# Sharing out the 180 edge-weight scatters of the build stage over the later stages of a four-layer graph network

## The chip, the cores and the metric

One kernel runs on one core of a Trainium2 chip. The metric is the device time of one execution in microseconds; lower is better. A core has TensorE (PE, matmuls and transposes), VectorE (DVE), ScalarE (ACT), GpSimd (POOL), a sync engine (SP) that starts transfers, and 16 DMA engines that all queues share.

## The reference, cut to what matters

Four graph layers run one after the other over 6250 nodes of 128 features and 206250 edges. Each takes a normalised copy `h` of the features and adds its result to `x`.

```python
h = relu(layernorm(x)); x = x + L0(h, Wq, Wk, Wv, Wo, edge_index)      # attention over the edges
h = relu(layernorm(x)); x = x + L1(h, edge_attr_128, src, dst, W1, b1, W2, b2)
h = relu(layernorm(x)); x = x + L2(h, edge_index, eps, w1, ..., beta2)  # two batch norms
h = relu(layernorm(x)); x = x + L3(h, edge_index, edge_weight)

def L3(x, edge_index, edge_weight):
    msg = x[edge_index[0]] * edge_weight[:, None]
    return segment_sum(msg, edge_index[1], num_segments=x.shape[0])
```

Only the last layer uses `edge_weight`.

## The kernel before, in words

The kernel turns the sparse edge list into dense 128 by 128 tiles, so that the sums over edges become matmuls. There are 49 row tiles (`HI`), each 49 x 128 columns wide. Two dense arrays are built in device memory: `edge_counts` (how many edges go from node to node, used by layers 0 to 2) and `dense_weights` (the sum of the edge weights for each pair of nodes, used by layer 3 alone).

`dense_weights` is made by GpSimd. `zero_weights` (line 89) clears it tile by tile. Then 1612 indirect DMAs (`ROW`), one for each column of the 128 x 1612 edge layout, add 128 edge weights each at 128 computed places. `scatter_weights` (line 395) issues them; the dictionary `SHARES` (line 54) says how many each stage issues. Four semaphores `c.landed` are used in turn, and scatter n waits until scatter n-4 has landed.

The stages run in a fixed order: setup, count, n0 (normalise), t0 (transposes), a small combine stage, q (a projection), attention, a general attention fallback, a0, v, o, b0 (transposes and projections), n1, h1 (split into bf16 parts), dense_in ("in"), a general fallback, a1, p1, p2, b1, n2, h2, dense_out ("out"), a fallback, a2, p3, bn1, p4, bn2, b2, n3, dense_weighted, a fallback and the store. Names in quotes or such as n0 and bn1 are the keys of `SHARES`. The fallbacks run one round and add zero for this input. "build" is the share of the count stage.

Each stage is an `nc.Block`: every engine gets its own instruction list, and at the end all engines meet at a barrier (`nc.all_engine_barrier` in `semaphores`, line 65) before any of them goes on. So a stage ends when its slowest engine ends, GpSimd included. In the count stage (`count_stage`, line 471) GpSimd gathers edge blocks, makes constants, issues the 50 clearing transfers and waits for them, and only then issues its 180 scatters. Meanwhile VectorE makes one-hot rows, TensorE multiplies them, ScalarE copies the counts out and SP stores them. In all other stages that have a share, the scatters are all that GpSimd does, and nothing in the stage waits for them.

The scatters are needed in `dense_weighted_stage` (line 407). Its `load` waits on SP and ScalarE for all of `c.landed` before the first weight tile is read:

```python
for k in range(PIECES):
    eng.wait_ge(c.landed[k], 16 * PER_PIECE)
```

Of the kernel before, what the change touches and what calls it, by code (L numbers as in the profile page):

```python
# [50 lines left out]
ROW_W = 8192  # L51
ZERO_COLS = HI * P // 8
ZEROS_AT_ONCE = 3
SHARES = {"build": 180, "n0": 14, "t0": 4, "q": 5, "attention": 643, "a0": 4, "v": 5, "o": 5, "b0": 4, "n1": 14, "h1": 8,
          "in": 390, "a1": 4, "p1": 5, "p2": 5, "b1": 4, "n2": 14, "h2": 8, "out": 240, "a2": 4, "p3": 5, "bn1": 12, "p4": 5,
          "bn2": 12, "b2": 4, "n3": 14}
assert sum(SHARES.values()) == ROW


# [335 lines left out]
def scatter_weights(nc, c, pool, stage):  # L395

    names = list(SHARES)
    first = sum(SHARES[k] for k in names[:names.index(stage)])
    for n in range(first, first + SHARES[stage]):
        j = n // PIECES + PER_PIECE * (n % PIECES)  # L400
# [1186 lines left out]
```

How the kernel before makes its waits and increments, by code:

```python
            @block.gpsimd  # L132
            def _(pool):
                nc.gpsimd.memset(src_rows[96:P, EDGES - whole:], 0).then_inc(pads_set, 1)
                nc.gpsimd.memset(dst_rows[96:P, EDGES - whole:], FAR_NODE).then_inc(pads_set, 1)
                nc.gpsimd.memset(c.weight[96:P, EDGES - whole:], 0.0).then_inc(pads_set, 1)
                pool.wait_ge(pads_set, 3)
                nc.gpsimd.memset(pad, FAR_NODE * 8192).then_inc(pad_made, 1)
                pool.wait_ge(pad_made, 1)
                nc.gpsimd.iota(edge_i, [[BLOCK, BLOCKS]], base=0, channel_multiplier=0).then_inc(constants_made, 1)
                nc.gpsimd.iota(part_i, [[1, 1]], base=0, channel_multiplier=1).then_inc(constants_made, 1)
                nc.gpsimd.iota(edge_col_i, [[BLOCK * QUARTER, 4]], base=0,
                               channel_multiplier=BLOCK).then_inc(constants_made, 1)
                pool.wait_ge(constants_made, 3)
                nc.gpsimd.memset(ones_h, 1.0).then_inc(constants_made, 1)
                for m in (c.ident, c.before):
                    nc.gpsimd.memset(m[:, :], 0.0).then_inc(masks_cleared, 1)
                nc.gpsimd.memset(c.ones[:, :], 1.0).then_inc(masks_cleared, 1)
                pool.wait_ge(masks_cleared, 3)
                nc.gpsimd.affine_select(out=c.ident[:, :], in_=c.ident[:, :], compare_op=ALU.not_equal, fill=1.0,
                                        base=0, pattern=[[-1, P]], channel_multiplier=1).then_inc(masks_made, 1)
```

## Time and profile before

| | |
|---|---|
| median of 3 runs | 4741.62 us (4739.67 to 4746.57) |
| profiled execution, its own time | 4743.46 us |
| its span, first to last instruction | 4741.7 us |
| mean granted TensorE clock | 0.905 of 2.4 GHz |
| PE busy | 3689.5 us (78%) |
| DVE busy | 2265.8 us (48%) |
| ACT busy | 1142.6 us (24%) |
| POOL busy | 2620.0 us (55%), of it 2527.7 us in 1612 scatters |

All times below are microseconds from the start of the span. In a timeline row the numbers are start and duration, then engine, line, operation, tensor written and read, and in brackets how long the engine had been idle and what released it. "issue" means that nothing visible held it back. A name with q behind it (DVEq, SPq) is an engine's instruction queue: at a stage's end such a releaser is another engine's part in the barrier. A share such as POOL 55% is an average over stages with different limits, so the stages are read one by one.

### The profile page before, as it was taken

To read this page: it belongs to the slowest core of one execution; us is meant where nothing else is said; L and a number is where in the kernel's file an instruction comes from. 1 tells how busy PE (TensorE), PEld (TensorE's weight loads), DVE (VectorE), ACT (ScalarE), POOL (GpSimd) and SP (SyncE) were. 2 spreads that over 40 slices of the span, in tenths; PEclk is the share of its full clock that TensorE was granted. 3 is DMA by queue.
4 is the path that set the end of the run, shared out by engine and by line. 5 is a ranking of instruction groups with operands and counts; after the bars stand their busy time and mean duration, and the time that the engine had idled before them with its cause. 6 is when DMAs were issued, how large, how long until landed. Compare 5 with 4: busy or idle time off the path is not lost. (4 is left out here: it accounts for less than half of the span.)

```text
span 4741.7 us, 65780 instructions
## 1 busy us (share of the span) xinstructions
PE 3689.5 (78%) x25023; PEld 2827.1 (60%) x25023; DVE 2265.8 (48%) x6910; ACT 1142.6 (24%) x1394; POOL 2620.0 (55%) x1712
## 2 busy tenths in 40 slices
PE   4777740027999999999953999999738897289997
PEld 3555530014777777777742878788524453189997
DVE  7999970034666666666635656555441102400000
ACT  2555530014545555455513000000120000200000
POOL 2000148867887878788316888788378884600000
PEclk8999975558999999999976999999879998689998
DMA  7999952239676776767633999999459996277774
GB/s 283 406 407 403 401 174 0 0 62 200 116 134 113 130 121 119 132 112 133 118 102 79 254 246 250 252 244 253 99 86 167 166 167 111 24 320 293 292 296 165
DMA packets 1212083, 881.10 MB, mean 186 GB/s; under 512 B 870135, under 2 KB 1156570, under 8 KB 1186427
## 3 DMA queue, kind: packets, MB, share of 16 engines
q1 hardware_dynamic: 696098, 507.18, 38.3%
q0 software_dynamic: 259984, 163.39, 19.8%
q10 hardware_dynamic: 255688, 206.33, 14.1%
q8 instruction: 201, 3.29, 0.3%
q14 instruction: 112, 0.91, 0.1%
HBM read 445.68 MB, written 273.68 MB: 152 GB/s over the span
## 5 line engine op out<-in xcount | busy, mean ns | idle before, releaser
L403 POOL DMA_INDIRECT dense_weights<-edge_w,place x1612 | 2527.7, 1568 | 716.6 <-issue 438.1
L1201 DVE TENSOR_TENSOR arena<-ps,arena 128x512 f32<-128x512 f32 (+1 forms) x637 | 420.5, 660 | 474.2 <-PE ps L1110 471.5
L1100 PE MATMUL ps<-arena 128*128 128x512 f32 (+1 forms) x1274 | 613.3, 571 | 38.0 <-DVE maxima L1183 36.8
L1121 PE MATMUL ps<-arena 128*128 128x129 f32 x4802 | 632.6, 275 | 0.3 <-DVE arena L1201 0.3
L441 PE MATMUL ps<-arena 128*128 128x128 f32 x4802 | 538.7, 276 | 58.9 <-DMA arena<-dense_weights 58.9
L1121 PEld LDWEIGHTS ps<-arena 128*128 128x128 f32 x4802 | 582.4, 191 | 1.6 <-issue 0.5
L441 PEld LDWEIGHTS ps<-arena 128*128 128x128 f32 x4802 | 538.5, 193 | 59.1 <-DMA arena<-dense_weights 59.1
L679 PE MATMUL ps<-arena 128*128 128x294 f16 (+5 forms) x2744 | 442.6, 299 | 152.9 <-DVE arena L613 151.6
L841 DVE TENSOR_SCALAR arena<-node_numbers,feature_keys 128x128 f32<-128x128 f32 x1764 | 395.2, 317 | 253.7 <-PE ps L815 247.4
L887 PE MATMUL ps<-arena 128*128 128x384 bf16 x2401 | 425.8, 333 | 115.7 <-DMA arena<-edge_counts 89.6
L679 PEld LDWEIGHTS ps<-arena 128*128 128x128 f16 x2744 | 316.9, 144 | 278.3 <-issue 131.1
L1110 PEld LDWEIGHTS ps<-ident,arena 128*128 128x128 f32 x2401 | 298.6, 141 | 279.8 <-issue 261.0
L613 DVE TENSOR_SCALAR arena<-arena 128x392 f16<-128x392 f16 (+3 forms) x1960 | 460.1, 311 | 0.0
L1165 ACT ACTIVATE arena<-arena,shift 128x512 f32<-128x512 f32 (+1 forms) x637 | 393.1, 683 | 254.3 <-DVE shift L1190 254.3
L808 PE MATMUL ps<-arena 128*128 128x384 bf16 x2401 | 400.3, 327 | 69.6 <-DMA arena<-edge_counts 69.6
L1183 DVE CUSTOM_DVE_ANT_0 arena<-ps,arena 128x512 f32<-128x512 f32 (+1 forms) x637 | 413.6, 650 | 58.0 <-ACT arena L1153 54.2
L887 PEld LDWEIGHTS ps<-arena 128*128 128x128 f16 x2401 | 227.1, 99 | 314.2 <-DMA arena<-edge_counts 140.2
L1153 ACT ACTIVATE arena<-arena,far_col 128x1536 bf16<-128x1536 f16 x196 | 311.2, 1590 | 416.4 <-DMA arena<-edge_counts 383.0
L815 PEld LDWEIGHTS ps<-arena 128*128 128x128 f32 x3528 | 400.3, 192 | 3.2
L815 PE MATMUL ps<-arena 128*128 128x128 f32 x3528 | 401.8, 275 | 0.0
L714 ACT ACTIVATE arena<-ps 128x784 f16<-128x784 f32 x392 | 322.9, 824 | 271.6 <-PE ps L679 268.8
L320 PE MATMUL ps<-ident,arena 128*128 128x128 f32 x350 | 61.3, 331 | 416.7 <-PEq L75 412.6
(245 smaller groups left out, 1982.7 us busy)
## 6 DMA issues: line engine op xcount, KB each, us to landing
dense_weights<-arena POOLq DMA_DIRECT2D x49, 3136.0 KB, 36.8
arena<-edge_counts SPq DMA_DIRECT2D x98, 1568.0 KB
arena<-in_edge_attr_dram ACTq DMA_DIRECT2D x196, 576.0 KB
arena<-dense_weights SPq DMA_DIRECT2D x25, 3136.0 KB
edge_counts<-arena SPq DMA_DIRECT2D x49, 1568.0 KB, 11.1
arena<-dense_weights ACTq DMA_DIRECT2D x24, 3136.0 KB
dense_weights<-edge_w,place POOLq DMA_INDIRECT x1612
h_table<-arena SPq DMA_DIRECT2D x16, 640.0 KB
```

Source lines behind the costliest of these rows:

```text
L403: nc.gpsimd.indirect_dma_start(c.dense_weights[:, :], bass.IndirectOffsetOnAxis(ap=c.place[:, j:j + 1], axis=0), c.weight[:, j:j + 1], Non ...
L441: last = nc.tensor.matmul(c.psum[t % 2][:, 0:D], ring[t % depth][:, h * P:(h + 1) * P], rows3[:, h, :], start=(h == 0), stop=(h == HI - 1))
L613: nc.vector.tensor_scalar(hot[n % HOT][:, 0:HI * WIDTH[k]], pattern[:, start_of[k]:start_of[k + 1]], hi_keys[:, q, k, b:b + 1], None, ALU. ...
L679: last = nc.tensor.matmul(banks[b % 3][:, d0:d1, 0:HI], low, spread[:, d0 - FIRST_D[k]:d1 - FIRST_D[k], :], start=(k == opens[e]), stop=(k ...
L808: last = nc.tensor.matmul(dense[:, 0:3 * D], count_tiles[t % 2][:, h, :], c.h_parts[:, h, :, :], start=(h == 0), stop=(h == HI - 1))
L815: last = nc.tensor.matmul(feats[:, 0:D], hots[m % HOT_F], loads[k // part][:, k % part, :], start=(k == 0), stop=(k == FEATURE_SLOTS - 1)) ...
L841: nc.vector.tensor_scalar(hots[m % HOT_F], c.node_f[:, :], c.feature_keys[:, col:col + 1], None, ALU.is_equal).then_inc(hot_ready, 1)
L887: last = nc.tensor.matmul(c.psum[k % 8][:, 0:3 * D], ring[n % depth][:, q, :], c.h_parts[:, t, :, :], start=(t == 0), stop=(t == HI - 1))
L1100: nc.tensor.matmul(ps_score[n % 3][:, 0:m * P], queries[:, t * P:(t + 1) * P], c.ht[:, a * P:(a + m) * P], start=True, stop=True).then_inc ...
L1121: last = nc.tensor.matmul(ps_sum[t % 2][:, 0:D + 1], turned[n % 4][:, q, :], h_rows[:, a + q, :], start=(a + q == 0), stop=(a + q == HI - 1))
L1183: nc.vector.tensor_tensor_reduce(out=score[:, a * P:(a + m) * P], in0=ps_score[n % 3][:, 0:m * P], in1=c.mask_tiles[t % 2][:, a:a + m, :]. ...
L1201: nc.vector.tensor_tensor(turned[n % 4][:, 0:m, :], ps_turn[n % 3][:, 0:m * P].rearrange("p (h d) -> p h d", d=P), c.count_tiles[t % 2][:, ...
```

## The change

The number of scatters per stage changes; their sum stays 1612, their order and data stay the same. No other line changes.

```diff
-SHARES = {"build": 180, "n0": 14, "t0": 4, "q": 5, "attention": 643, "a0": 4, "v": 5, "o": 5, "b0": 4, "n1": 14, "h1": 8,
-          "in": 390, "a1": 4, "p1": 5, "p2": 5, "b1": 4, "n2": 14, "h2": 8, "out": 240, "a2": 4, "p3": 5, "bn1": 12, "p4": 5,
-          "bn2": 12, "b2": 4, "n3": 14}
+SHARES = {"build": 0, "n0": 16, "t0": 5, "q": 7, "attention": 706, "a0": 5, "v": 7, "o": 7, "b0": 5, "n1": 17, "h1": 11,
+          "in": 414, "a1": 5, "p1": 7, "p2": 7, "b1": 5, "n2": 17, "h2": 11, "out": 250, "a2": 5, "p3": 7, "bn1": 14, "p4": 7,
+          "bn2": 14, "b2": 5, "n3": 58}
```

By stage: build -180; attention +63; n3 +44; in +24; out +10; n1, h1, n2 and h2 +3 each; n0, q, v, o, p1, p2, p3, bn1, p4 and bn2 +2 each; t0, a0, b0, a1, b1, a2 and b2 +1 each.

## Rows read from the trace of the kernel before

**Rows 1.** The page's 40 slices: GpSimd's busy tenths, and TensorE's granted clock.
```profile
POOL 2000148867887878788316888788378884600000
PEclk8999975558999999999976999999879998689998
```

**Rows 2.** Timeline, end of the count stage: first scatter, last store, last VectorE work.
```profile
650.67 2.00 POOL L403 DMA_INDIRECT dense_weights<-edge_w,place  x1 [24.67 <-DMA dense_weights<-arena]
...
659.74 0.35 SPq L560 DMA_DIRECT2D edge_counts<-arena  x1
...
678.30 0.15 DVE L649 TENSOR_SCALAR eps_plus<-ps 128x1 f32<-128x1 f32 x1
```

**Rows 3.** Timeline, last scatter of the build and first work of stage n0.
```profile
987.19 1.55 POOL L403 DMA_INDIRECT dense_weights<-edge_w,place  x1 [0.30 <-issue]
...
993.99 6.79 DVE L348 TENSOR_REDUCE stat_a<-arena 128x50 f32<-128x6400 f32 x1 [315.48 <-PEq L75]
```

**Rows 4.** Busy by stretch: a:b, us, PE, PEld, DVE, ACT, POOL (instructions), PEclk, DMA, GB/s.
```profile
679.00:994.00 315.00, 0.00 (x0) 0.00 (x0) 0.01 (x1) 0.00 (x0) 258.80 (x168) 0.50 0.21 0
...
1063.00:2426.00 1363.00, 1321.54 (x8477) 1010.21 (x8476) 824.86 (x2107) 679.14 (x834) 995.30 (x645) 0.99 0.69 126
...
2589.00:3384.00 795.00, 786.24 (x5929) 632.10 (x5929) 463.82 (x1958) 0.00 (x0) 606.86 (x391) 0.99 0.95 246
```

**Rows 5.** Timeline, attention: scatters first and last, last VectorE work, next stage's start.
```profile
1063.39 1.55 POOL L403 DMA_INDIRECT dense_weights<-edge_w,place  x1 [5.48 <-POOLq L75]
...
2308.43 1.55 POOL L403 DMA_INDIRECT dense_weights<-edge_w,place  x1 [1.29 <-DMA dense_weights<-edge_w,place]
...
2351.82 10.03 SPq L1081 DMA_TRANSPOSE arena<-edge_counts  x1
...
2422.67 0.41 DVE L1212 TENSOR_SCALAR arena<-ps,den,good 128x128 f32<-128x128 f32 x1
...
2425.64 0.20 POOL L1257 MEMSET arena<- 128x129 f32 x1 [115.67 <-POOLq L75]
```

**Rows 6.** Timeline, GpSimd's first instruction after dense_in, and after dense_out.
```profile
3383.89 1.47 POOL L931 IOTA arena<- 128x1612 int32 x1 [46.23 <-ACTq L927]
...
4002.55 1.02 POOL L936 DMA_INDIRECT arena<-h_table,arena  x1 [45.81 <-DVE arena L972]
```

**Rows 7.** Timeline, short stages: GpSimd's pauses at the barriers, matmuls, VectorE before a barrier.
```profile
1034.16 1.55 POOL L403 DMA_INDIRECT dense_weights<-edge_w,place  x1 [7.65 <-ACTq L309]
...
3414.77 12.67 PE L287 MATMUL ps<-arena,mats 128*128 128x512 f32 x26 [1.59 <-PEq L75]
...
3427.76 1.03 DVE L1539 SCALAR_TENSOR_TENSOR arena<-arena 128x512 f32<-128x512 f32 x2 [0.17 <-ACT arena L1537]
...
3429.51 10.97 PE L287 MATMUL ps<-arena,mats 128*128 128x512 f32 x26 [2.07 <-PEq L75]
3430.11 1.54 POOL L403 DMA_INDIRECT dense_weights<-edge_w,place  x1 [5.39 <-DVEq L277]
...
3452.46 1.54 POOL L403 DMA_INDIRECT dense_weights<-edge_w,place  x1 [2.93 <-PEq L339]
...
4064.66 1.54 POOL L403 DMA_INDIRECT dense_weights<-edge_w,place  x1 [3.28 <-DVEq L277]
...
4114.76 1.54 POOL L403 DMA_INDIRECT dense_weights<-edge_w,place  x1 [4.14 <-PEq L339]
```

**Rows 8.** Timeline, stage h1: a scatter beside VectorE's subtraction, and the last.
```profile
2575.06 6.96 DVE L758 TENSOR_TENSOR arena<-arena 128x1280 f32<-128x1280 f32 x5
...
2579.67 2.50 POOL L403 DMA_INDIRECT dense_weights<-edge_w,place  x1 [0.30 <-issue]
...
2584.33 1.55 POOL L403 DMA_INDIRECT dense_weights<-edge_w,place  x1 [0.30 <-issue]
```

**Rows 9.** Timeline, stage n3 into dense_weighted: last scatter, first loads of weight tiles.
```profile
4142.37 2.50 POOL L403 DMA_INDIRECT dense_weights<-edge_w,place  x1 [0.30 <-issue]
...
4153.71 97.20 SPq L423 DMA_DIRECT2D arena<-dense_weights  x6
```

## The prediction

> **What bounds the kernel now.** I read the 40 slices first, for a place where one engine works alone. In slices 7 and 8 TensorE is granted its low level while GpSimd is busy [rows 1]. The busy time by stretch makes it sharp: from 679 to 994 us PE, DVE and ACT do nothing and only GpSimd works [rows 4]. Then the timeline of both ends of that hole: VectorE's last work of the count stage ends at 678.30 + 0.15 = 678.5 us, the first scatter starts at 650.67 and the last ends at 987.19 + 1.55 = 988.7 us; VectorE starts n0 at 993.99 after 315.48 us idle [rows 2, 3]. So the 180 scatters of the build (338.1 us, 1.88 us each) set the end of the count stage by 310.2 us. Everywhere else the question is what GpSimd's pause at each barrier leaves: 115.67 us behind attention, 46.23 us behind dense_in, 45.81 us behind dense_out, and 2.93 to 7.65 us between short stages [rows 5 to 7].
>
> **Removed: the 180 in the build.** Nothing else there reaches past 678.5 us that I can see: the clearing had landed before 650.67, and the last store of counts, issued at 659.74 [rows 2], lands at about 671 by the page's median of 11.1 us for that transfer. What is late next is VectorE. The exit itself is not shown for that case. From GpSimd's end to VectorE's start it took 993.99 - 988.74 = 5.25 us. Short stages show what it matters who is last: with VectorE last, GpSimd starts 1.32 us later (3428.79 to 3430.11); with GpSimd last, 2.93 us [rows 7]. The difference, 1.6 us, taken off 5.25 leaves 3.65 us, so n0 starts at 682.1. The exit lies between 0.7 (the short stage's 1.32, less the 0.6 by which VectorE is ahead of GpSimd) and 5.25 us. **Saved: 311.9 us (310.3 to 314.8).**
>
> **Price of one moved scatter.** 1.55 us and 0.30 us of issue, 1.85 us, where it need not wait for a landing [rows 3]. Over attention the pace is slower: from 1063.39 to 2308.43 + 1.55 are 643 scatters, 1.94 us each, because some wait for an older one to land beside the tile transfers [rows 5].
>
> **Attention, +63.** GpSimd ends at 2309.98, the stage's last VectorE work at 2423.08, and the next stage starts at 2425.64 [rows 5]. The last tile transposes are over at 2361.9; up to there I keep 1.94 us (26.8 scatters), behind it 1.85 us (36.2 scatters, 67.0 us): GpSimd ends at 2429.0. This exit takes 2.56 us with VectorE last, so 2.56 + 1.6 = 4.2 us with GpSimd last: 2433.1 against 2425.64, **+7.5 us**. Ends: 6.3 (exit of only 2.93 us) and 10.8 (1.94 us throughout). Does the stage itself slow down? TensorE is busy 1321.54 of the stretch's 1363 us at a clock of 0.99 with the scatters beside it [rows 4], and the 63 come where the scatters used to be over; there is 3% to gain or lose for all of them together, so I take no.
>
> **dense_in, +24.** GpSimd ended at 3383.89 - 46.23 = 3337.66. 24 scatters at 1.85 to 1.94 us bring it to 3382.1 to 3384.2, and with an exit of 2.93 us to 3385.0 to 3387.1; it was 3383.89 [rows 6]. The middle is **+2.2 us** (1.1 to 3.2).
>
> **dense_out, +10.** 18.5 us into a pause of 45.81 us [rows 6]: nothing. The cover is the matmul tail and the merges; without it the ten would cost 18.5 us.
>
> **n3, +44.** Now GpSimd's last scatter ends at 4144.87 and the first weight loads start at 4153.71, held by the landing of the last table store [rows 9]. 44 x 1.85 = 81.4 us more: GpSimd ends at 4226.3. Nothing of the stage hides this; all four engines wait. The loads start after the exit (about 2.3 us to SP) or after the last landing: that scatter starts at 4224.7, and since scatters four apart (7.4 us) hardly wait for each other, it lands by 4232.1. I take 4229.7: **+76.0 us** (75.2 to 78.4).
>
> **Short stages, +39 besides n3.** GpSimd pauses 21 times behind a short stage's scatters, first n0's 7.65, last b2's 4.14 us; q's stands at attention's start [rows 5, 7]. In order: n0 7.65, t0 7.71, q 5.48, a0 4.01, v 4.90, o 3.52, b0 3.55, n1 9.82, h1 3.10, a1 4.09, p1 5.39, p2 3.38, b1 2.93, n2 9.24, h2 3.10, a2 3.82, p3 3.42, bn1 3.28, p4 4.81, bn2 3.25, b2 4.14. The least of each kind of stage is the exit when GpSimd is last: 2.93 us, 3.10 in h1 and h2, 3.28 in bn1 and bn2. The rest is slack; the bill is 1.85 us for each added scatter less the slack (t0's pause holds the combine stage, its slack is about 1.65). One scatter: t0 0.2, a0 0.8, b0 1.2, a1 0.7, b1 1.85, a2 1.0, b2 0.6. Two: q 1.15, v 1.7, o 3.1, p1 1.2, p2 3.25, p3 3.2, bn1 3.7, p4 1.8, bn2 3.7. Three: h1 and h2 5.55 each. n0, n1 and n2 have pauses of 7.65, 9.82 and 9.24 us, since their end is a store's landing; their 3.7, 5.55 and 5.55 us fit. **Sum +40.3 us.** Ends: 36, if exits are 0.2 us shorter in each, and 47, if matmuls also lose clock in the longer gaps: p1's 26 matmuls took 12.67 us and p2's 10.97 [rows 7], but where GpSimd now ends the stage by 3 us this 1.7 us is covered.
>
> **Sum.** -311.9 + 7.5 + 2.2 + 76.0 + 40.3 = -185.9. The span of 4741.7 becomes 4555.8, the profiled execution, 1.8 us longer than its span, 4557.6; the median of the runs lies 1.8 us below the profiled time, so 4555.7.
>
> **A rule against moving them beside VectorE.** In h1, scatters beside VectorE's subtraction of two SBUF tensors took 2.50 us instead of 1.55, and those behind it 1.55 again [rows 8]. The Trainium skill, page "SBUF — State Buffer", section "Who interferes with whom", says that a VectorE instruction with two SBUF inputs and a GpSimd instruction that reads SBUF block each other; by that rule the trace agrees. My sum takes 1.55, since the added ones go out last, when VectorE is done. The result with 2.50 is the first rival.
>
> **The rivals.** *Port.* Every scatter added to n0, o, n1, h1, p1, n2 and h2 (18) meets such an instruction and costs 0.95 us more. The ten outside n0, n1 and n2 give 9.5 us; in n0, n1, n2 they exceed the slack by 1.4, 2.1 and 2.7 us. Sum 15.7: 4571. For it: the 2.50 us row. Against: the last of h1 is at 1.55 [rows 8].
>
> *Covered.* The short stages don't end with GpSimd, and the 40.3 us fall away: 4515. Against: after bn1 the barrier opens 3.28 us after a scatter, with every other engine done before [rows 7].
>
> *Clock.* The idle 315 us at 0.50 [rows 4] pay for the full level in attention. At a mean of 0.93 there, 1321.54 us become about 1407: +85, 4641. Against: dense_in also runs at 0.99, with no such rest before it [rows 4].
>
> *Slower.* The scatters' pace in attention is the contention itself, and more of them in the same stretch raise it. 706 scatters end the stage; from a pace of 2.20 us on (1063.4 + 706 x 2.20 = 2616.6, 187.6 later than 2429.0) the gain is gone, and at 2.25 the time is 4778. Against: GpSimd already issues one behind the other there, so 63 more prolong the row of scatters without making it denser; the pace has no reason to change.
>
> **How the numbers follow.** Forecast 0.87, port 0.05, covered 0.03, clock 0.03, slower 0.02. The terms' ends together reach from 4545 (-314.8 + 6.3 + 1.1 + 75.2 + 36 = -196.2 from 4741.6) to 4571 (-310.3 + 10.8 + 3.2 + 78.4 + 47 = -170.9). The range 4544 to 4573 also takes in the port rival. Faster 0.97 (forecast, port, covered, clock), same 0.01, slower 0.02; "same" is within 0.2%, about what a measurement of this kernel can tell from no change.
>
> **What would show each step.** VectorE starts n0 at about 682 with an idle of some 3.6 us, and no stretch of the span leaves PE, DVE and ACT all idle but n3's tail, from about 3889 to 3968 on the new time line. Attention starts at 752.5 or so, its tiles keep their period, GpSimd's pause into the fallback shrinks from 115.67 to about 4.2 us. bn1's pause stays at 3.28. Before the first weight load all engines wait on GpSimd. The prediction is wrong if the count stage has another late end behind 678.5, if scatters issued in the tails take 2.50 us, or if tile periods in attention grow.

## The result, and the profile after

The changed kernel takes 4561.16 us (median of 4 runs, 4559.21 to 4569.78) against 4743.67 us before: ratio 0.9619, 95% interval 0.9603 to 0.9636. The forecast was 4556; the measured time lies inside its range of 4544 to 4573. The profiled execution took 4559.5 us with a span of 4557.7, 184.0 us shorter than before; the forecast of the span was 185.9 us shorter. A second measurement of the same program gave 4573.86 us (ratio 0.9632, 0.9616 to 0.9649, against 4747.71 for the kernel before, measured beside it); it is taken up below, under after_again.

The page's slices of the kernel after: where [rows 1] had GpSimd busy at TensorE's low clock, in slices 7 and 8, no such stretch is left: slice 7 now holds n0 to q and the start of attention, and slice 8 attention at 9 tenths of PE. A shorter one has appeared in front of the last layer, in slices 34 and 35, where PE shows 2 and 0 tenths, GpSimd 7 and 6, and the granted clock 6 and 5.

```profile
PE   4777762999999999995389999994588972099997
DVE  7999993666666666663545555554111024000000
POOL 2000006877888788774778878886788857600000
PEclk8999996999999999997689999997799986599998
```

Timeline of the kernel after, end of the count stage (answers to [rows 2, 3]). VectorE is now last; its idle in front of n0 fell from 315.48 to 1.19 us:

```profile
678.85 0.14 DVE L650 TENSOR_SCALAR tiles_i<-bad 128x1 int32<-128x1 f32 x1
680.19 6.79 DVE L348 TENSOR_REDUCE stat_a<-arena 128x50 f32<-128x6400 f32 x1 [1.19 <-PEq L75]
680.78 1.68 POOL L403 DMA_INDIRECT dense_weights<-edge_w,place  x1 [53.89 <-PEq L339]
```

The end of attention (answers to [rows 5]): GpSimd's last of 706 scatters, VectorE's and SP's last work, and the next stage.

```profile
751.67 1.55 POOL L403 DMA_INDIRECT dense_weights<-edge_w,place  x1 [3.04 <-POOLq L75]
...
2109.64 1.55 POOL L403 DMA_INDIRECT dense_weights<-edge_w,place  x1 [0.30 <-issue]
2111.31 0.41 DVE L1212 TENSOR_SCALAR arena<-ps,den,good 128x128 f32<-128x128 f32 x1
2111.81 0.32 SPq L1089 DMA_DIRECT2D attended<-arena  x1
2115.31 0.21 POOL L1257 MEMSET arena<- 128x129 f32 x1 [4.12 <-POOLq L75]
```

From attention's first scatter to the next stage it is 2115.31 - 751.67 = 1363.6 us; before, 2425.64 - 1063.39 = 1362.3 [rows 5].

The end of dense_in (answers to [rows 6]); its first scatter is at 2292.55, before at 2588.97:

```profile
2292.55 1.55 POOL L403 DMA_INDIRECT dense_weights<-edge_w,place  x1 [3.17 <-POOLq L75]
...
3086.63 1.55 POOL L403 DMA_INDIRECT dense_weights<-edge_w,place  x1 [0.30 <-issue]
3093.78 1.47 POOL L931 IOTA arena<- 128x1612 int32 x1 [5.61 <-ACTq L927]
```

801.2 us from the first scatter to the IOTA; before, 3383.89 - 2588.97 = 794.9. GpSimd's pause is 5.61 us, though GpSimd itself was the last to end (3088.18; VectorE's last work in dense_in ends at 3085.97).

Short stages (answers to [rows 7, 8]): the start of h1 behind n1's 17 scatters, one of the added scatters of h1, and the pauses behind bn1 and b2:

```profile
2265.43 1.54 POOL L403 DMA_INDIRECT dense_weights<-edge_w,place  x1 [5.31 <-PEq L733]
...
2284.12 1.55 POOL L403 DMA_INDIRECT dense_weights<-edge_w,place  x1 [0.30 <-issue]
...
3797.08 1.54 POOL L403 DMA_INDIRECT dense_weights<-edge_w,place  x1 [3.34 <-DVEq L277]
...
3853.43 1.54 POOL L403 DMA_INDIRECT dense_weights<-edge_w,place  x1 [2.93 <-PEq L339]
```

The end of n3 (answers to [rows 9]): the weight loads start 117.06 us after n3's first scatter (3853.43), before 38.95 us (4114.76 to 4153.71):

```profile
3963.31 1.54 POOL L403 DMA_INDIRECT dense_weights<-edge_w,place  x1 [0.31 <-issue]
3970.49 0.83 SPq L423 DMA_DIRECT2D arena<-dense_weights  x2
```

The ledger, each term from stage start to stage start in both traces (attention and dense_in without the fallback behind them, dense_out with it; the short stages are eighteen differences, 41.9 us together, the largest h2's 5.7 and h1's 5.7, the smallest t0's -0.3):

| term | forecast (its ends) | first profile |
|---|---|---|
| build | -311.9 (-310.3 to -314.8) | -313.8 |
| attention | +7.5 (6.3 to 10.8) | +1.4 |
| dense_in | +2.2 (1.1 to 3.2) | +6.3 |
| dense_out | 0 | -0.6 |
| short stages without n0, n1, n2 | +40.3 (36 to 47) | +41.9 |
| n0, n1, n2 | 0 | +3.4 |
| n3 to the first load | +76.0 (75.2 to 78.4) | +78.1 |
| sum | -185.9 | -183.3 |

The rest to 184.0 are tenths in the fallbacks and in dense_weighted. Attention, dense_in and the n stages missed their ends; that they nearly cancel in the sum (-6.1, +4.1 and +3.4) is luck. The median of 4561.16 is 5.5 us over the forecast's 4555.7: 1.9 us are the span's, and the rest is the step from profile to median. The forecast took 1.8 us off the profiled time, and here the median is 1.7 us above it.

### The profile page after: what moved, and what is told of

Same layout as the page of the kernel before. It is cut to its first block and busy times, and to the rows that moved or that the text cites. A ratio compares the mean times of both kernels' runs of the same rounds, so it can differ in the third digit from the quotient of the medians.

```text
span 4557.7 us, 65781 instructions
## 1 busy us (share of the span) xinstructions
PE 3696.9 (81%) x25023; PEld 2829.7 (62%) x25023; DVE 2266.2 (50%) x6910; ACT 1142.6 (25%) x1394; POOL 2614.3 (57%) x1712
## 5 line engine op out<-in xcount | busy, mean ns | idle before, releaser
L679 PEld LDWEIGHTS ps<-arena 128*128 128x128 f16 x2744 | 316.7, 144 | 278.9 <-issue 123.7
L887 PEld LDWEIGHTS ps<-arena 128*128 128x128 f16 x2401 | 228.8, 100 | 321.3 <-DMA arena<-edge_counts 143.1
L808 PEld LDWEIGHTS ps<-arena 128*128 128x128 f16 x2401 | 235.4, 98 | 228.1 <-DMA arena<-edge_counts 77.6
```

The source lines that it names most:

```text
L679: last = nc.tensor.matmul(banks[b % 3][:, d0:d1, 0:HI], low, spread[:, d0 - FIRST_D[k]:d1 - FIRST_D[k], :], start=(k == opens[e]), stop=(k ...
L808: last = nc.tensor.matmul(dense[:, 0:3 * D], count_tiles[t % 2][:, h, :], c.h_parts[:, h, :, :], start=(h == 0), stop=(h == HI - 1))
L887: last = nc.tensor.matmul(c.psum[k % 8][:, 0:3 * D], ring[n % depth][:, q, :], c.h_parts[:, t, :, :], start=(t == 0), stop=(t == HI - 1))
```

## The experiments

The theory: a scatter costs 1.85 us where GpSimd ends the stage and nothing elsewhere, so the gain is the 180 less what reappears. First the price alone, with everything exposed.

**all_to_n3.** The 180 go where nothing hides them.

```diff
-SHARES = {"build": 180, ... "n3": 14}
+SHARES = {"build": 0, ... "n3": 194}
```

> All 180 scatters of the build go to n3 (194 there), every other share as before. What each theory gives, from the profiled executions of before (4741.7 us span) and after (4557.7). Theory (a scatter costs its 1.85 us wherever GpSimd ends the stage, and is free where it doesn't): 313.8 us saved in the build, 180 x 1.85 = 333 us added in n3 less its slack of about 4, plus an exit some 2 us longer: 16 to 19 us slower than before, about 4760. Attention's GpSimd pause stays near 115 us. Rival (moving alone pays, for instance because scatters in the build were slower than elsewhere, 1.88 us, or because the idle stretch cost something by itself): at or below 4742.

Measured: 4760.67 us against 4745.79, ratio 1.0031 (1.002 to 1.0043), 15 us slower. First scatter of n3 and first weight load in its trace:

```profile
3797.97 1.54 POOL L403 DMA_INDIRECT dense_weights<-edge_w,place  x1 [4.14 <-PEq L339]
...
4166.41 0.83 SPq L423 DMA_DIRECT2D arena<-dense_weights  x2
```

That is 368.4 us, 251.4 more than with 58 scatters in the kernel after: 1.85 us for each of 136. So leaving the build is worth nothing by itself; the gain is all in what the other stages hide.

**long_only.** Do the short stages have slack?

```diff
-SHARES = {"build": 0, "n0": 16, "t0": 5, ... "bn2": 14, "b2": 5, "n3": 58}
+SHARES = {"build": 0, "n0": 14, "t0": 4, ... "bn2": 12, "b2": 4, "n3": 97}   # attention 706, in 414, out 250
```

> As after, but the short stages keep the shares of before; their 39 scatters (18 stages with one to three each, and n0, n1, n2) go to n3, which gets 97. Theory: the short stages give back 42 to 45 us (41.9 in the ledger of the two traces without n0, n1, n2, 3.4 in these), n3 takes 39 x 1.85 = 72 us: 27 to 30 us slower than after, about 4590. Rival 1 (the short stages have no slack worth anything, each scatter costs 1.85 there too): equal to after, about 4561. Rival 2 (the scatters there cost nothing): 72 us slower than after, 4633.

Measured: 4597.55 us, ratio 0.9689 (0.9672 to 0.9705): 36 us over the kernel after, 24 over its second measurement. The first scatter of n3 and the first load:

```profile
3817.39 1.54 POOL L403 DMA_INDIRECT dense_weights<-edge_w,place  x1 [3.60 <-PEq L339]
...
4007.36 0.83 SPq L423 DMA_DIRECT2D arena<-dense_weights  x2
```

Stage by stage, the short stages and n0, n1 and n2 give back 48.2 us, more than the theory's 42 to 45, n3's stretch grows by 72.9, and attention and dense_in, whose scatters are unchanged, are 5.6 and 5.1 us longer (each with its fallback). The slack is real (72.9 - 48.2 = 24.7 us), rivals 1 and 2 fall, and the last two numbers are the first sign that those stages vary.

**build14_out261.** Only what lay behind VectorE's end was on the path; so some scatters may stay.

```diff
-"build": 0, "out": 250, "n3": 58
+"build": 14, "out": 261, "n3": 33
```

> As after, but 14 scatters go back into the build, 11 more into dense_out, and n3 has 33 instead of 58. Theory (only the part of the 180 behind VectorE's end was on the path): 14 scatters from 650.7 us at 1.9 us end at about 677.5, under VectorE's 679; with GpSimd's longer exit the build costs 1 to 3 us; dense_out still ends with VectorE (GpSimd at 3720 against 3723 on the time line of after) or up to 2 us later; n3 gives back 25 x 1.85 = 46 us. 42 to 45 us faster than after, about 4518. Rival (the build is hurt by any scatter, since they compete with its transfers or with VectorE's one-hot rows): the count stage ends over 5 us later, and less than 40 us are gained.

Measured: 4530.51 us, ratio 0.9551 (0.9535 to 0.9567), 31 us under the kernel after, 43 under its second measurement. n3's stretch fell by 47.8 us (46 expected), dense_out with its fallback cost 0.4, but the build cost 6.6 us instead of 1 to 3, as the rival said. The largest part of what is missing from the expected 42 to 45 us is again attention, 9.0 us longer with its fallback at the same 706 scatters. Timeline of this kernel, GpSimd's scatters in the build and the first of n0:

```profile
650.93 2.29 POOL L403 DMA_INDIRECT dense_weights<-edge_w,place  x1 [24.61 <-DMA dense_weights<-arena]
...
661.60 3.60 POOL L403 DMA_INDIRECT dense_weights<-edge_w,place  x1 [0.31 <-issue]
...
681.81 1.55 POOL L403 DMA_INDIRECT dense_weights<-edge_w,place  x1 [0.30 <-issue]
687.42 1.55 POOL L403 DMA_INDIRECT dense_weights<-edge_w,place  x1 [4.06 <-PEq L339]
```

The count stage's VectorE still ended at 678.8. It wasn't hurt; the scatters were: the first seven took 2.2 to 3.6 us beside its last one-hot rows and key work, and only the rest 1.55. So 14 end at 683.4 instead of 677.5. The kernel before had this too, hidden under the 180: its first eight scatters took 17.3 us instead of 12.4, one of them this:

```profile
661.31 3.60 POOL L403 DMA_INDIRECT dense_weights<-edge_w,place  x1 [0.30 <-issue]
```

The rival's number for the build holds, but VectorE and the end of its work were not what suffered; whether VectorE or the count stage's transfers slow the scatters, no run separates. The error was in my count of how many fit.

**sems13.** Is the slow pace in attention the wait for the fourth-last landing? The columns that are in flight together are then 124 apart instead of 403, so the order of the scatters changes along with the wait.

```diff
-PIECES = 4
+PIECES = 13
```

> Shares as after, but 13 semaphores in turn instead of 4, so scatter n waits for the landing of n-13 only. Theory A (the pace of 1.93 us in attention and dense_in comes from the wait for the fourth-last landing): the pace falls to 1.85, GpSimd's pause behind attention grows from 4 to about 55 us and behind dense_in from 5.6 to about 40 us; the time falls by what GpSimd cost there: attention 1 to 2 us, dense_in 6 to 7 us, n0 up to 2: 8 to 11 us faster than after, about 4551. Theory B (the transfers or GpSimd's own work set the pace, and the wait only shows it): pauses and time stay, 4561, or GpSimd is held elsewhere in the row.

Measured: 4556.47 us, ratio 0.96 (0.9584 to 0.9616). GpSimd's first work behind attention and behind dense_in in this kernel:

```profile
2113.64 0.20 POOL L1257 MEMSET arena<- 128x129 f32 x1 [54.14 <-POOLq L75]
...
3088.89 1.47 POOL L931 IOTA arena<- 128x1612 int32 x1 [24.33 <-ACTq L927]
```

The pauses are 54.14 and 24.33 us instead of 4.12 and 5.61: theory A as to the cause of the pace (55 expected behind attention). The traces show it directly: in the kernel after, 94 of attention's scatters start on the landing of an older one, with 52.4 us of pause beyond the usual 0.30 between them; in sems13 none does, and a scatter itself takes 1.55 us in both. That the new order of columns has a part in it isn't excluded, but there is no wait left for it to act on. Behind dense_in 40 were expected and 24.33 came, since the row of scatters ended only 25.7 us earlier and 7.0 of them shortened the stage. The median fell by 4.7 us (17.4 against the second measurement), less than the 8 to 11 of the expectation. The spans differ by 2.9: dense_in gave 6.9 and attention 1.7, as expected, but n0 gave 0.1, and the fallback behind attention, the short stages and n3 with the last layer were 2.6, 1.9 and 1.4 us longer.

**att730.** Is attention at its edge with 706?

```diff
-"attention": 706, "n3": 58
+"attention": 730, "n3": 34
```

> As after, with 24 scatters moved from n3 to attention (730, n3 34), 4 semaphores. Theory (attention is at its edge with 706): attention grows by 40 to 45 us and n3 shrinks by 44: the time stays at 4561 within 6 us, GpSimd's pause behind attention stays at 4.1 us. Rival (attention still had room, its end was another engine's): over 15 us faster than after.

Measured, one run: 4571.49 us. GpSimd behind attention:

```profile
2163.06 0.21 POOL L1257 MEMSET arena<- 128x129 f32 x1 [5.57 <-POOLq L75]
```

Attention with its fallback took 1466.5 us, 49.8 more than in the first profile of the kernel after and 42.1 more than in the second (below), where 24 scatters are 44 to 47. No room was left, so the rival falls. The pause was expected to stay at 4.1 us and is 5.57. The time is 10 us above the first measurement of the kernel after, more than the 6 of the expectation, and 2 below the second; dense_in, with unchanged scatters, is 6.4 us longer than in the first profile.

**long_rows.** What is the exit? The exit is the time from the last engine's end to the next stage's first work; with GpSimd last it is 2.9 to 3.5 us behind a short row of scatters and 5.6 behind dense_in.

```diff
-"p3": 7, "bn1": 14, "n3": 58
+"p3": 27, "bn1": 45, "n3": 7
```

> As after, with 20 scatters moved from n3 to p3 (27) and 31 to bn1 (45); n3 keeps 7. All stand where GpSimd ends the stage, so the total changes by exits alone. Theory A (GpSimd's exit at a barrier, 2.9 to 3.5 us behind 5 to 14 scatters and 5.6 us behind 414, grows with the length of the unbroken row of scatters): the pauses behind p3 and bn1 rise from 3.0 and 3.3 to 4 us or more. Theory B (the exit belongs to the kind of stage): they stay at 3.0 and 3.3 within 0.3 us. n3 with 7 scatters ends with its table store, so its last 7 x 1.85 = 13 us of slack are lost: about 13 us minus the slack of n3, some 3 to 10 us slower than after.

Measured, one run: 4596.35 us. The first scatter behind p3 and behind bn1:

```profile
3823.64 1.54 POOL L403 DMA_INDIRECT dense_weights<-edge_w,place  x1 [3.89 <-PEq L1384]
...
3911.58 1.54 POOL L403 DMA_INDIRECT dense_weights<-edge_w,place  x1 [5.07 <-DVEq L277]
```

p3's pause rose from 2.99 to 3.89 with 27 scatters in place of 7, bn1's from 3.34 to 5.07 with 45 in place of 14: theory A (p3's a little under its 4 us), and not theory B's 0.3 us. The other runs show the same in n3, from GpSimd's end to the first load, which also waits for the last landing: 4.1 us behind 33 scatters, 5.6 behind 58, 6.5 behind 97, but 5.8 behind 194. So length is not the whole of it. The total is 35 us over the kernel after instead of 3 to 10. By stages: p3 +37.9, bn1 +59.0, n3's stretch -79.0 (51 scatters less are 94, the rest was slack that 7 scatters don't use), together 18 where 3 to 10 were expected; the other 16 are attention (+7.7) and dense_in (+8.6) again, with unchanged scatters. I had left these out.

**after_again.** The kernel after once more, to tell variation of the execution from the program's.

> The changed kernel unaltered, profiled a second time. Question: attention with 706 scatters lasted 1416.7 us in its first profile (start of the stage to the first work of a0), but 1422 to 1426 in three variants with the same 706, and dense_in 821.6 against 820 to 830. Theory A (GpSimd's pace there differs from execution to execution, as scatters meet the tile transfers in another phase): these two lengths move by some us again, and the span moves with them. Theory B (the program fixes it): 1416.7 and 821.6 within 1 us, span 4557 to 4559.

Measured: 4573.86 us (4569.1 to 4576.38), the profiled execution 4569.1. GpSimd behind attention and behind dense_in:

```profile
2121.27 0.21 POOL L1257 MEMSET arena<- 128x129 f32 x1 [4.09 <-POOLq L75]
...
3101.60 1.47 POOL L931 IOTA arena<- 128x1612 int32 x1 [5.62 <-ACTq L927]
```

And attention's first and last scatter:

```profile
751.51 1.55 POOL L403 DMA_INDIRECT dense_weights<-edge_w,place  x1 [3.06 <-POOLq L75]
...
2115.63 1.55 POOL L403 DMA_INDIRECT dense_weights<-edge_w,place  x1 [0.30 <-issue]
```

So the stage took 1369.8 us against 1363.6 in the first profile, 7.5 more than before: the forecast's own figure. dense_in moved by only 0.2. Theory A for attention; for dense_in (820 to 830 in the variants) this pair doesn't show it. VectorE's last work is not later (1359.9 us behind the first scatter, 1360.1 in the first profile); the pauses on landings are, 58.1 us together against 52.4. Of the 9.6 us by which the two spans differ (4567.3 and 4557.7), attention holds 7.7, its fallback included. Whether the chip or the execution makes the difference isn't shown; the first four runs alone, 4559.21 to 4569.78, lie 10.6 us apart. The pauses, 4.09 and 4.12, say that GpSimd's last scatter moved and the next stage with it. In the kernel before there were 115 us of pause to absorb that.

**before13.** Does the 13-semaphore row help without the move?

```diff
-PIECES = 4
+PIECES = 13      # SHARES as before, 180 in the build
```

> The kernel before with 13 semaphores in turn and its own shares (180 in the build). Theory (in the kernel before, GpSimd ends neither attention nor dense_in, so its pace there buys nothing): 4742 to 4747, no change; GpSimd's pauses grow from 116 to about 155 us behind attention and from 46 to about 65 us behind dense_in. Rival (fewer landing waits help the stages themselves): faster by over 5 us.

Measured: 4749.18 against 4747.71 us, ratio 1.0004 (0.9994 to 1.0014): no change. GpSimd behind attention and behind dense_in:

```profile
2428.25 0.20 POOL L1257 MEMSET arena<- 128x129 f32 x1 [171.34 <-POOLq L75]
...
3386.07 1.47 POOL L931 IOTA arena<- 128x1612 int32 x1 [70.10 <-ACTq L927]
```

Its pauses are 171.34 us behind attention and 70.10 behind dense_in (expected 155 and 65). The rival falls: a faster GpSimd is worth something only after the change has put it at the end of those stages.

**balanced13.** From all this, the fill of every stage worked out anew.

```diff
-PIECES = 4
+PIECES = 13
-"build": 0, "attention": 706, "h1": 11, "in": 414, "h2": 11, "out": 250, "bn1": 14, "bn2": 14, "n3": 58
+"build": 10, "attention": 730, "h1": 8, "in": 424, "h2": 8, "out": 260, "bn1": 12, "bn2": 12, "n3": 14
```

> 13 semaphores in turn and shares filled to each long stage's edge: build 10, attention 730, dense_in 424, dense_out 260, h1, h2, bn1 and bn2 as before (8, 8, 12, 12), n3 14 again. From the traces of after and sems13: n3 gives back 78 us (44 x 1.85 less nothing), h1, h2, bn1 and bn2 19 us (5.7, 5.7, 3.8, 3.8), dense_in stays 6 to 7 us shorter than in after, attention 1 us, the build costs 0 to 2 us. Theory (time = where GpSimd ends a stage, at 1.85 us for each scatter there): about 4561 - 78 - 19 - 7 = 4457, 4452 to 4466. Rival (landings set the pace once the wait is gone, so attention and dense_in end later with 730 and 424): above 4470.

Measured: 4459.11 us (4454.32 to 4460.04), ratio 0.9393 (0.9378 to 0.9409): about 102 us faster than the first measurement of the kernel after, and inside the 4452 to 4466 of the expectation. First scatter of n0, GpSimd behind attention, dense_in and dense_out, and the first weight load:

```profile
679.76 1.55 POOL L403 DMA_INDIRECT dense_weights<-edge_w,place  x1 [3.81 <-PEq L339]
...
2112.64 0.21 POOL L1257 MEMSET arena<- 128x129 f32 x1 [9.10 <-POOLq L75]
...
3080.79 1.47 POOL L931 IOTA arena<- 128x1612 int32 x1 [6.09 <-ACTq L927]
...
3706.76 1.02 POOL L936 DMA_INDIRECT arena<-h_table,arena  x1 [7.35 <-DVE arena L972]
...
3865.53 30.52 SPq L423 DMA_DIRECT2D arena<-dense_weights  x3
```

With 10 in the build, n0 still starts at 679.8; 24 more scatters in attention leave 9.10 us of pause, where 24 more with four semaphores had cost their full price; n3's stretch is 39.3 us (from 3826.26), near the 38.95 of the kernel before. Against sems13 the last layer and n3 give back 79.4 us and h1, h2, bn1 and bn2 19.0, where 78 and 19 were expected.

## Why the prediction was right, and which steps missed

**Build.** Right in place and size, 313.8 against 311.9. The exit was taken at 3.65 us and is 1.19 us (678.99 to 680.19), near the lower end of 0.7; VectorE's own end moved 0.5 us later. I had built it from the longer exit of 5.25 us less a constant, but that length belongs to the row of 180 scatters and not to the count stage: GpSimd's pause there was 5.80 us behind 180 scatters (before), 4.06 behind 14 (build14_out261).

**Price of a scatter, and n3.** 1.85 us held: 251.4 us for 136 scatters in all_to_n3. n3 was 2.1 us over, its exit taken at 3.4 and measured at 5.6 (3964.85 to 3970.49).

**The exit when GpSimd is last** is the step that failed: I took it as constant for a kind of stage. Behind 5 to 14 scatters it is 2.9 to 3.5 us, and there the forecast of 40.3 us came out at 41.9. Behind 27 it is 3.9, behind 45 it is 5.1, behind dense_in's 414 it is 5.6, which with 46.9 us for the 24 added scatters, where I had 45.5, makes +6.3 instead of +2.2. In n0, n1 and n2, counted as free, the pauses are still 4.9, 5.3 and 5.0 us and the stages 3.4 us longer together. In n0 it isn't GpSimd's end: in sems13 that comes 1.85 us earlier in the stage (33.97 us behind the first scatter instead of 35.82), and the stage is only 0.14 us shorter (40.53 and 40.67). What ends it, a later landing of the table store for one, isn't shown, and n1 and n2 stay open. Attention fits the length of the row badly, with 4.1 us behind 706 scatters in five traces and 5.6 behind 730. What makes the exit longer was not tried, and stays open. The prediction's first paragraph also gives 2.93 to 7.65 us for all short stages' pauses; its own list runs to 9.82, and the bill goes by the list.

**Attention.** The working (GpSimd's end at 1365.6 us after the first scatter, +7.5) is met to a tenth in the second profile (2117.2 - 751.5 = 1365.7) and missed by 6 us in the first, where GpSimd ended after 1359.5. The term was a draw from a spread that I hadn't seen: the kernel before doesn't show that its landing waits add up differently each time. Two errors also hid in it. The 2.56 us exit of the kernel before was not one with VectorE last: behind VectorE SP still stored `attended` (issued at 2423.17, landed 1.5 us later), and the stage ended behind that landing. So the 4.2 us worked out from it for GpSimd last, 4.12 and 4.09 in the traces, were right only as a number.

**dense_out.** Right: its pause fell from 45.81 to 26.92 us and its length, with the fallback, by 0.6.

**The rivals.** *Port*: the scatters added to h1 took 1.55 us, as forecast, because they came behind VectorE's last subtraction. The section "Who interferes with whom" of the Trainium skill's page "SBUF — State Buffer" says that a VectorE instruction with two SBUF inputs contends with a GpSimd instruction that reads SBUF; by that rule the trace agrees in h1's 2.50 us [rows 8]. In build14_out261, where scatters did stand beside VectorE's last work of the count stage, seven took 2.2 to 3.6 us, 6.8 us more than 1.55 each. *Covered*: ruled out by long_only. *Clock*: the granted clock over attention and dense_in after the change:

```profile
751.70:2115.00 1363.30, 1323.04 (x8477) 1010.58 (x8475) 824.71 (x2107) 679.14 (x834) 1092.52 (x706) 0.98 0.70 126
2292.00:3094.00 802.00, 785.70 (x5929) 631.83 (x5929) 464.23 (x1960) 0.00 (x0) 643.99 (x415) 0.99 0.95 244
```

0.98 and 0.99 against 0.99 and 0.99 [rows 4], with PE busy 1323.0 us against 1321.5, and VectorE's last work in attention 0.4 us later behind the first scatter (1360.1 and 1359.7): next to no price for the lost rest. *Slower*: the pace didn't rise with 63 more; it was 1.93 us (1359.5 over 706) in the first profile and 1.93 in the second.

## What to carry to other kernels

With a barrier at each stage's end, background work is nearly free up to the moment at which the slowest other engine ends (n0 still grew by 1.0 us), and full price beyond; move it until each stage's pause is just used up, and leave what fits in the stage it came from. Where background work is put at the edge, its own small waits and its spread come onto the path: take the waits away first (here 13 semaphores instead of 4, worthless before the move and 24 scatters' room after it). Fill a stage from the longest time seen, not from one profile.

## What was not expected of the hardware

The pause of all engines behind a row of indirect DMAs of GpSimd grew with the row, 3.0 to 3.9 us from 7 to 27 scatters and 3.3 to 5.1 from 14 to 45, while the last scatter's own duration stayed 1.54 us. Behind attention's 706 it was 4.1 us each time. With another engine last it was 1.2 us even in the count stage. The same program ended attention's scatters 6.2 us apart in two executions, with 52.4 and 58.1 us of pauses on landings, and the medians of two measurements of it lay 12.7 us apart (4561.16 and 4573.86), with those of the kernel before 4.0 apart.
